# W1 kept in SBUF with a VectorE copy per block, residual added in memory, sums loaded on two queues

### What is the reference?

```python
h = h + attention(layernorm(h))
x = layernorm(h)
G = bk_green_diag(-2 + clip(x @ v_w + v_b, -3, 3) - 1j)   # forward and backward recurrence over tokens
logits = x @ gate_w + gate_b                              # 8 experts, the best 2, shares sum to 1
hid = gelu(einsum('bnd,edf->bnef', x, w1) + b1)           # 192 -> 768, each expert
y = einsum('bnef,efd->bned', hid, w2) + b2                # 768 -> 192
ffn = einsum('bne,bned->bnd', comb, y)
return h + ffn + bk_scale * (clip([G.real, G.imag]) @ out_w + out_b)
```

### What was edited?

All eight experts' W1 is loaded once into SBUF, in four transfers behind those of W2. The first expert of a block is still fetched from DRAM by its number, into buffers that attention has left (`W1A`); the second is copied by VectorE from the resident W1 into one of two such buffers (`W1B`). VectorE's work around the start of the blocks is put in another order. The residual `h` is written to the first half of `sums` in DRAM before any block, and the blocks' writes add there instead of overwriting; VectorE's own add of `h` goes. The second half of `sums` is loaded by ScalarE's queue, the first by SyncE's.

```diff
+            for k in range(4):                                   # SyncE, behind W2
+                e = slice(E // 4 * k, E // 4 * (k + 1))
+                sp.dma_start(W1[:, e, :], w1[:, e, :]).then_inc(s_w1r, 16)
...
             def load_w1(b):
                 w = b % NW
                 if b >= NW:
                     sp.wait_ge(s_h1, 4 * (b - NW + 1))
-                for k in range(2):
-                    e = nc.sync.value_load(ebi[0:1, 2 * b + k:2 * b + k + 1], min_val=0, max_val=E - 1)
-                    sp.dma_start(W1[:, w, k, :], w1[:, bass.DynSlice(e, 1), :].rearrange("p e f -> p (e f)")).then_inc(s_w1[w][k], 16)
+                e = nc.sync.value_load(ebi[0:1, 2 * b:2 * b + 1], min_val=0, max_val=E - 1)
+                sp.dma_start(W1A[w], w1[:, bass.DynSlice(e, 1), :].rearrange("p e f -> p (e f)")).then_inc(s_w1[w], 16)
...
+            sp.wait_ge(s_dr, 16)
+            by_token = sums[1:1 + P * T, :].rearrange("(p t) n -> p t n", p=P)
+            for t in range(T):
+                sp.wait_ge(s_dbr[dve_use["proj", t] % 3], read_count(dve_use["proj", t]))
+                sp.dma_start(by_token[0:ROWS[t], t, :], h[0:ROWS[t], t, :]).then_inc(s_res, 16)
...
-            for k, into in enumerate((acc, acc2)):
-                sp.dma_start(into[:, :, :], sums[SECOND * k + 1:SECOND * k + 1 + P * T, :].rearrange("(p t) n -> p t n", p=P)).then_inc(s_sld, 16)
+            sp.dma_start(acc[:, :, :], by_token).then_inc(s_sld, 16)
...
                     pool.indirect_dma_start(out=sums, out_offset=bass.IndirectOffsetOnAxis(ap=slot_row[:, b:b + 1], axis=0),
-                                            in_=ysb[:, b % 3, :], in_offset=None).then_inc(s_put[b % 3], 16)
+                                            in_=ysb[:, b % 3, :], in_offset=None, compute_op=ALU.add).then_inc(s_put[b % 3], 16)
-            pool.wait_ge(s_dr, 16)
+            pool.wait_ge(s_res, 16 * T)
             write_blocks(0, 5)
...
+            for b in range(LAST[0] - 3, LAST[0]):                # ScalarE, behind its last gelu
+                act.wait_ge(s_put[b % 3], 16 * (b // 3 + 1))
+            act.dma_start(acc2[:, :, :], sums[SECOND + 1:SECOND + 1 + P * T, :].rearrange("(p t) n -> p t n", p=P)).then_inc(s_sld, 16)
...
+            def copy_w1(b):                                      # VectorE
+                e = nc.vector.value_load(ebi[0:1, 2 * b + 1:2 * b + 2], min_val=0, max_val=E - 1)
+                if b >= 2:
+                    dve.wait_ge(s_h1, 4 * (b - 1))
+                dve.tensor_copy(W1B[b % 2], W1[:, bass.DynSlice(e, 1), :].rearrange("p e f -> p (e f)")).then_inc(s_w1b, 1)
+            dve.wait_ge(s_w1r, 64)
+            dve.wait_ge(s_eb, 1)
+            copy_w1(0)
+            (the three steps of comb, moved up from behind b1s)
...
             dve.wait_ge(s_w2, 64)
-            dve.wait_ge(s_eb, 1)
-            for b in range(2):
-                copy_w2(b)
+            copy_w2(0)
+            copy_w1(1)
+            (the copy to feats, moved here from ahead of copy_w2)
+            copy_w2(1)
...
                 if n in TURNS:
                     b = TURNS.index(n)
+                    copy_w1(b + 2)
                     copy_block(b)
                     copy_w2(b + 2)
...
             for b in range(len(TURNS) + 1, NB):
-                if b == LAST[1]:
-                    dve.wait_ge(s_sld, 32)
-                    for n in (slice(0, T - 1), slice(T - 1, T)):
-                        rows = ROWS[n.start]
-                        dve.tensor_tensor(acc[0:rows, n, :], acc[0:rows, n, :], h[0:rows, n, :], ALU.add).then_inc(s_all, 1)
+                if b + 2 < NB:
+                    copy_w1(b + 2)
                 copy_block(b)
                 if b + 2 < NB:
                     copy_w2(b + 2)
-            dve.wait_ge(s_all, 2)
+            dve.wait_ge(s_sld, 32)
             dve.tensor_tensor(acc[:, :, :], acc[:, :, :], acc2[:, :, :], ALU.add).then_inc(s_all, 1)
...
                 for k in range(2):                               # TensorE, hidden(b)
-                    pe.wait_ge(s_w1[w][k], 16 * (b // NW + 1))
+                    if k == 0:
+                        pe.wait_ge(s_w1[w], 16 * (b // NW + 1))
+                    else:
+                        pe.wait_ge(s_w1b, b + 1)
```

More of the change, by code:

```diff
@@ L70, in vit_block @@
         vmask = const("vmask")
-        early = sb("early", [P, NW * 2 * FW + E * FM * D])
+        early = sb("early", [P, E * FW + E * FM * D])
         pT = sb("pT", [P, CK, N + D])
@@ L184, in vit_block @@
         bk = sb("bk", [R, D])
-        W1 = early[:, 0:NW * 2 * FW].rearrange("p (w k f) -> p w k f", w=NW, k=2)
-        W2 = early[:, NW * 2 * FW:].rearrange("p (e m n) -> p e m n", e=E, m=FM)
+        W1 = early[:, 0:E * FW].rearrange("p (e f) -> p e f", e=E)
+        W1A = [buf[:, :, :].rearrange("p a n -> p (a n)")[:, 0:FW] for buf in (q, aT, a1T)]
+        W1B = [buf[:, :, :].rearrange("p a n -> p (a n)")[:, 0:FW] for buf in (fT, xT)]
+        assert NW == len(W1A)
+        W2 = early[:, E * FW:].rearrange("p (e m n) -> p e m n", e=E, m=FM)
         W2B = vrep[:, :, :].rearrange("p b n -> p (b n)")[:, 0:2 * FM * D].rearrange("p (k m n) -> p k m n", k=2, m=FM)
@@ L288, in vit_block @@
         s_sct = sem("tokens_scattered")
-        s_w1 = [[sem(f"hidden_weights_landed{i}_{k}") for k in range(2)] for i in range(NW)]
+        s_w1 = [sem(f"hidden_weights_landed{i}") for i in range(NW)]
+        s_w1r = sem("all_hidden_weights_landed")
+        s_w1b = sem("second_hidden_weights_copied")
         s_w2b = sem("second_output_weights_copied")
@@ L304, in vit_block @@
         s_dr = sem("sums_cleared")
+        s_res = sem("residual_written")
         s_row = sem("slot_rows_ready")
@@ L1005, in _ @@
             dve.tensor_copy(vrev[:, :].rearrange("p (b s) -> p b s", b=B), vrow[:, :].rearrange("p (b s) -> p b s", b=B)[:, :, ::-1]).then_inc(s_vrc, 1)
+            def copy_w1(b):
[6 more added lines that the diff above has]
+            copy_w1(0)
+            for k in range(2):
+                route(dve.tensor_tensor(comb[:, k, :, :], oh[:, k, :, :], xk[:, k, :, SHARE:SHARE + 1].broadcast_to([P, T, E]), ALU.mult))
+            dve.tensor_tensor(comb[:, 0, :, :], comb[:, 0, :, :], comb[:, 1, :, :], ALU.add).then_inc(s_cb, 1)
             route(dve.tensor_scalar(ebm[:, :], ebf[:, :], float(E - 1), None, ALU.min))
@@ L1012, in _ @@
             dve.tensor_reduce(b1s[:, :, :], b1p[:, :, :, :], AX_X, ALU.add).then_inc(s_b1s, 1)
-            for k in range(2):
-                route(dve.tensor_tensor(comb[:, k, :, :], oh[:, k, :, :], xk[:, k, :, SHARE:SHARE + 1].broadcast_to([P, T, E]), ALU.mult))
-            dve.tensor_tensor(comb[:, 0, :, :], comb[:, 0, :, :], comb[:, 1, :, :], ALU.add).then_inc(s_cb, 1)
             def copy_block(b):
@@ L1031, in copy_block @@
                 dve.tensor_scalar(ysb[:, b % 3, :], ps[:, 4 + b % 2, 0:D], xg[:, b, SHARE:SHARE + 1], None, ALU.mult).then_inc(s_yc, 1)
-            dve.wait_ge(s_ct, 1)
-            dve.wait_ge(s_set, filled("feats"))
-            dve.tensor_copy(feats[0:E, :], psf[0:E, 4 * 512:4 * 512 + N]).then_inc(s_ctc, 1)
             def copy_w2(b):
@@ L1044, in _ @@
             dve.wait_ge(s_w2, 64)
-            dve.wait_ge(s_eb, 1)
-            for b in range(2):
-                copy_w2(b)
+            copy_w2(0)
+            copy_w1(1)
+            dve.wait_ge(s_ct, 1)
+            dve.wait_ge(s_set, filled("feats"))
+            dve.tensor_copy(feats[0:E, :], psf[0:E, 4 * 512:4 * 512 + N]).then_inc(s_ctc, 1)
+            copy_w2(1)
             dve.memset(det[:, 0, :], 0.0)
@@ L1107, in _ @@
                     copy_w2(b + 2)
-            dve.wait_ge(s_all, 2)
+            dve.wait_ge(s_sld, 32)
             dve.tensor_tensor(acc[:, :, :], acc[:, :, :], acc2[:, :, :], ALU.add).then_inc(s_all, 1)
-            dve.wait_ge(s_all, 3)
+            dve.wait_ge(s_all, 1)
             for t in range(T):
@@ L1373, in hidden @@
                 w = b % NW
+                weights_of = W1A[w], W1B[b % 2]
                 def sums_of(f, k, c):
@@ L1389, in hidden @@
                             at = P * f + HP * c
-                            pe.matmul(sums_of(f, k, c), W1[:, w, k, at:at + HP], XT[:, b % 2, 1 - f // 3, HP * k:HP * k + HP], start=(b >= 2 and k == 0 and f % 3 == 0), stop=False)
+                            pe.matmul(sums_of(f, k, c), weights_of[k][:, at:at + HP], XT[:, b % 2, 1 - f // 3, HP * k:HP * k + HP], start=(b >= 2 and k == 0 and f % 3 == 0), stop=False)
                 for k in range(2):
@@ L1396, in hidden @@
                                 at = F + P * n + HP * c
-                                ins = pe.matmul(sums_of(3 * a + n, k, c), W1[r, w, k, at:at + HP], XT[r, b % 2, a, HP * k:HP * k + HP], start=False, stop=(k == 1 and n == 2))
+                                ins = pe.matmul(sums_of(3 * a + n, k, c), weights_of[k][r, at:at + HP], XT[r, b % 2, a, HP * k:HP * k + HP], start=False, stop=(k == 1 and n == 2))
```

### What did one profiled run look like?

One profiled execution on the slowest core, in us unless ns is written; L12 is line 12 of the kernel. 1 busy time (PEld: TensorE's weight loads), 2 busy tenths in 40 slices (PEclk: granted clock), 3 DMA queues, 4 the chain that ended last, 5 costly groups with the idle time before them and its releaser, 6 DMA issues.

```text
span 201.3 us, 6730 instructions
## 1 busy us (share of the span) xinstructions
PE 173.5 (86%) x2506; PEld 137.0 (68%) x2506; DVE 107.6 (53%) x381; ACT 106.0 (53%) x405; POOL 76.8 (38%) x107
## 2 busy tenths in 40 slices
PE   7999798699989798797865978699999889899973
PEld 5897595466767575575754336588888778788763
DVE  6004576755336187456585880868772845326134
ACT  2005646597876756747513101677777677765500
POOL 8902100284665764867727420003320251311200
PEclk9999999999999999999996699999999999999999
DMA  5992004769999997000001374788998888781142
GB/s 161 375 234 60 3 20 142 111 153 180 195 183 220 341 428 300 22 23 0 23 20 61 71 251 143 247 273 282 302 323 247 287 293 283 244 281 71 35 183 90
DMA packets 18799, 36.04 MB, mean 179 GB/s; under 512 B 1974, under 2 KB 13208, under 8 KB 18256
## 3 DMA queue, kind: packets, MB, share of 16 engines
q1 hardware_dynamic: 17024, 33.21, 57.2%
q0 software_dynamic: 1136, 2.02, 3.0%
q10 hardware_dynamic: 608, 0.40, 0.7%
HBM read 27.44 MB, written 8.16 MB: 177 GB/s over the span
## 4 chain that ended last, share of the span: by engine, by line
PE 42%; issue 13%; DMA 13%; DVE 11%; SPq 6%; ACT 6%; POOL 4%; ACTq 2%; DVEq 0%; POOLq 0%
PE ps L1408 7%; PE ps L1390 5%; PE ps L1274 4%; PE ps L1397 4%; DMA mid<-slots_in 4%; ACT Eb L669 3%; PE ps L1209 3%; PE ps L1257 3%; POOL Eb L561 3%; DMA early<-in_w 3%; DMA fT<-in_places 3%; DMA mid<-sums 2%; DVE mx L852 2%; PE ps L1228 2%; DMA sums<-mid,slot_row 2%
## 5 line engine op out<-in xcount | busy, mean ns | idle before, releaser
L769 ACT ACTIVATE mid<-ps,b1s 128x64 f32<-128x64 f32 x156 | 33.2, 354 | 1.7 <-PE ps L1397 1.7
L561 POOL TENSOR_TENSOR Eb<-Eb,rs 128x400 f32<-128x400 f32 (+2 forms) x23 | 20.2, 879 | 35.2 <-DVE rs L879 35.1
L612 POOL DMA_INDIRECT sums<-mid,slot_row x11 | 12.9, 1174 | 46.6 <-DVE mid L1031 45.4
L1408 PE MATMUL ps<-early,mid 128*64 x156 | 28.1, 330 | 0.0
L1410 PE MATMUL ps<-vrep,mid 128*64 128x192 f32 x156 | 28.1, 331 | 0.0
L1408 PEld LDWEIGHTS ps<-early,mid 128*64 128x64 f32 x156 | 20.3, 137 | 4.7 <-issue 2.3
L669 ACT ACTIVATE Eb<-ps,mx 128x100 f32<-128x100 f32 (+1 forms) x60 | 19.8, 345 | 5.9 <-DVE mx L852 3.0
L1390 PE MATMUL ps<-XT,early 128*64 128x64 f32 x624 | 21.0, 223 | 2.0 <-DMA early<-in_w 2.0
L1390 PEld LDWEIGHTS ps<-XT,early 128*64 128x64 f32 x624 | 20.6, 138 | 3.0 <-DMA early<-in_w 2.5
L852 DVE TENSOR_REDUCE mx<-ps 128x4 f32<-128x400 f32 (+2 forms) x23 | 13.4, 583 | 16.6 <-PE ps L1209 10.3
L758 ACT ACTIVATE XT<-ps 128x256 f32<-128x256 f32 x13 | 5.0, 383 | 30.5 <-PE ps L1366 29.1
(11 more groups left out here) (206 smaller groups left out, 370.1 us busy)
## 6 DMA issues: line engine op xcount, KB each, us to landing
early<-in_w SPq DMA_DIRECT2D x26, 576.0 KB, 5.4
early<-in_w SPq DMA_DIRECT2D x4, 1152.0 KB, 12.1
slots_in<-zero SPq DMA_DIRECT2D x1, 3977.0 KB, 26.3
pT<-in_patches SPq DMA_DIRECT2D x6, 392.0 KB, 6.9
sums<-zero SPq DMA_DIRECT2D x1, 1152.0 KB, 28.4
mid<-slots_in SPq DMA_DIRECT2D x22, 48.5 KB, 3.5
mid<-sums SPq DMA_DIRECT2D x2, 480.0 KB, 4.0
vrep<-values SPq DMA_DIRECT2D x2, 384.0 KB
```

Of the source, the lines that this page charges most:

```text
L561: pool.tensor_tensor(e, e, rs[0:m, i % NE_, 0:nh, None].broadcast_to([m, nh, w]), ALU.mult).then_inc(s_pr, 1)
L612: pool.indirect_dma_start(out=sums, out_offset=bass.IndirectOffsetOnAxis(ap=slot_row[:, b:b + 1], axis=0), in_=ysb[:, b % 3, :], in_offset ...
L769: act.activation(hT[:, b % 2, f, HP * k:HP * k + HP], ps[:, 2 * (b % 2) + f // 3, c:c + HP], ACT.Gelu_apprx_tanh, bias=b1s[:, 2 * b + k, f ...
L1408: one = pe.matmul(ps[0:HP, 4 + b % 2, 0:D], hT[:, b % 2, f, 0:HP], W2[:, bass.DynSlice(e, 1), f, :].rearrange("p e n -> p (e n)"), start=( ...
```

### What were the times without the change?

| | |
|---|---|
| time, median of 3 | 204.34 us (204.2 to 205.09) |
| the profiled execution | 203.18 us, span 201.3 us |
| TensorE, VectorE, ScalarE, GpSimd busy | 86%, 53%, 53%, 38% of the span |
| granted TensorE clock from 120 us on | 1.00 of full speed |
| the chain that ended last, by engine | PE 42%, issue 13%, DMA 13%, DVE 11% |
| moved by DMA | 36.04 MB, of it W1: 26 loads of 576 KB |
| `outputs` of blocks 5 to 10 begin, in the chain | 155.44, 161.11, 166.90, 172.40, 177.64, 182.88 us |
| first two scan steps on VectorE begin | 128.59, 129.09 us |
| DMA moved in 75 to 80 us and in 95 to 100 us | 300 GB/s and 20 GB/s |

### What was expected?

The prediction saw TensorE busy in most of the 13 blocks, VectorE becoming a co-limiter, and a transfer chain at the end. Terms -1.0 (end), -1.3 (gaps, faster transfers), +0.5 and +0.5 gave about -1.3: 203.0 us, range 199.8 to 206.2.

### Did it help?

New time over old: 0.970, so faster.

The changed kernel took 198.68 us (median of 4, 198.0 to 202.92) beside 204.72 us of the kernel before (204.2 to 208.49): a ratio of 0.970, 95% interval 0.964 to 0.976. About 6 us went, where 1.3 us were forecast. Executions of one kernel differ by some per cent, and every ratio here compares the quick ones of both kernels.

What follows compares the result with a forecast made beforehand.

Steps and rivals of the forecast that it cites:

- gaps and faster transfers: In the 13 blocks: fewer waits and quicker transfers without the second expert's W1 fetch, 1.3 us less.
- TensorE's pace: In the 13 blocks: TensorE's pace is 5.2 to 5.8 us per block.
- The earlier start: Ahead of the blocks: an earlier start of 1.4 us, set with removed waits against the added copies.
- VectorE as a co-limiter: Until the scan ends: VectorE needs 5.1 us per block; seven copies (7.7 us) meet about 5 us of removed waits.
- The scan's end: VectorE's scan during the blocks: its end moves from 161.36 to 162 or 163 us.
- The copy behind the backward scan: Ninth copy, behind the backward scan's transfer: TensorE loses about 0.5 us, up to 2 if that stays slow.
- The end: Chain after the last blocks: residual add and copy's wait leave it, about 2 us less, 1 given back to adding writes.
- The early load of all W1: During attention: loading all W1 (4.6 MB) may cost 0.5 us.

### Why was the prediction right in direction and wrong in size?

The main cause of the gain is that the second expert's W1 no longer streams in for each block. With that stream cut from the kernel before, for all blocks but the first three, and nothing else changed (the later blocks then compute with another block's weights), the ratio was 0.972 (0.959 to 0.985); with the stream alone put back into the changed kernel, it was 1.002 (0.994 to 1.010). From the step at which the experts' numbers are ready to the end, the traces gain 3.9 us (88.2 to 84.3 us). The change with its new end undone (the residual written to memory, the adding writes and the second queue) gains 3.4 (88.2 to 84.8). The new end alone gains 1.6 (88.2 to 86.7), of which 1.1 lie in the end and the rest goes with fewer stops in that trace; together they give less than the sum. Untraced, the share is not settled: with the new end undone the ratio was 1.002 in one group and 0.988 (0.973 to 1.003) in another, and the new end alone measured 1.036, which stays unexplained.

The forecast was 1.3 us: 1 from the end, 1.3 from gaps and faster transfers, less 0.5 for a copy behind the backward scan and 0.5 for the early load. It had the direction right, but the largest part of the gain was not among its reasons.

- **The step that failed: TensorE's pace.** The prediction took a block's 5.2 to 5.8 us as TensorE's own pace, and so saw in an added VectorE load of 5.1 us per block only a co-limiter. The pace without the stream is 4.72 us. The rest was time in which TensorE stood still with no semaphore to wait for, always ahead of the same ten matmuls of the hidden layer: 2.49 us are listed as idle over five blocks, and the step in which they lie took 3.8 us longer there than without a stop. Those rows stood in the trace of before, as "issue", and the sum had no term for them beyond 1.3 us for all gaps and faster transfers together, for which it gave no working. Between the results of blocks 6 and 10 the gain was 2.8 us, and the four stops in that stretch had lengthened their steps by 2.9 us. A second trace of before has 1.8 us over 18.9 in that stretch and 1.9 us of stops, the new end alone 2.0 and 2.1. SyncE's pace of issuing did not set these blocks: from 155 to 190 us of before TensorE waited 0.2 us for tokens and nothing for weights.
- **What TensorE lacked: its next instructions, as far as the traces tell.** That the traffic causes the stops is shown: none in seven traces without the full second stream, some in all four with it. That it does so by delaying instruction packets is argued, from close timing: at all sixteen stops TensorE goes on 2.2 to 2.6 us behind the start of the latest packet of the profile's kind "instruction", and in none of the eleven traces does it pass that place sooner behind one. From that place to the start of the next packet 2.7 to 3.6 us pass in blocks 6 to 10 of before, and 0.5 to 1.0 in the same blocks with the stream cut. No run delayed such a packet by itself. The Trainium skill, "Trainium Architecture — The Big Picture", "The software stack", has instructions of 64 bytes, loaded into each engine's memory when the program is loaded; the size fits the 66 bytes per instruction of this profile, but its packets move while the kernel runs.
- **The earlier start: right, and larger.** VectorE's scan was to start 1.4 us earlier; it started 2.3 us earlier, counted from the experts' numbers, and block 0's result came 1.7 us earlier.
- **VectorE as a co-limiter: right, and too mild.** Block 2 was to wait for its copy about as long as for its transfer before; that wait was 0.45 us, and it became 1.93. Blocks 0 to 6 take 30.3 us, 2.1 more than before, and from about 128 to 163 us the chain of work that ended last runs through VectorE. The run without copies and without the stream shows what they hide: 27.15 us. The prediction set 7.7 us of copies against 6.4 us of removed waits and earlier start and left the 1.3 us between them out of its sum; up to block 6 the changed kernel lost 0.4. The scan's end, expected 0.6 to 1.6 us later, came 0.6 earlier, counted from the experts' numbers, since the start was earlier still.
- **The copy behind the backward scan: the charge of 0.5 us was not due.** The transfer landed after 2.6 us in place of 6.5 and VectorE did not wait for it. The hazard was real: with the stream put back, the wait was 1.90 us and cost TensorE 1.04.
- **The end: right mechanism, the saving mis-sized.** 2 us were to be saved and 1 given back to the adding writes. It gained 1.5 in the changed kernel: from the start of block 10's write to the load of the sums 3.8 us passed, 3.7 before, though GpSimd spends 1743 ns on an adding write in place of 1174. That the give-back was so small goes with the traffic: with the second stream running, adding writes took 3.9 us (the new end alone) and 5.15 us (the stream put back), overwriting ones 3.7 and 3.2 in the two traces of before. The second queue gained nothing that the trace shows: the load takes 4.87 us.
- **The early load of all W1: charged 0.5, cost nothing that shows.** From GpSimd's first step on the moments to the experts' numbers 94.0 to 96.2 us passed in the seven traces with it, and 94.0 to 96.2 in the four without.

The first pair of traces explains 3.9 of the about 6 us of the first comparison. A later pair, both taken on one chip, differs by 7.8 us over the same stretch (91.9 to 84.1), so single executions of before differ more than those of the changed kernel do (84.1 to 84.9 in three traces). In a later group the kernel before took 202.7 to 210.9 us and the changed one 199.8 to 203.7, and the stops differ between the two traces of before (2.49 and 3.36 us listed as idle), so the untraced executions probably held more of them; that is argued, and the rest stays open.

### What carries over to other kernels?

An idle gap that the profile puts down to "issue", at the same instruction of each block, is a price to be named before the engine's pace is taken for its own limit: compare a block in a quiet stretch (4.72 us here) with one under full DMA traffic. A transfer that no engine waits for long can still be dear, through what comes later beside it: here tokens (3.5 us to land, 2.6 without it), a 4.6 KB transfer on a serial chain (6.5 us, 2.6 without it) and, by the timing, instruction packets. And a copy on an engine with slack is not free while that engine also runs a serial scan: it cost 3 us here, and was worth it only since the bytes cost more.

### What did the runs show of the hardware?

TensorE stopped at a fixed place of its program in all four traces with the full second stream, with 0.16 to 1.34 us listed as idle at a time. In one of them the DMA engines were 84% busy with 273 GB/s (155 to 180 us of before); at 47% and 135 GB/s (the same window with the stream cut) it did not stop. At each of the sixteen stops it went on 2.2 to 2.6 us behind the start of a packet of kind "instruction". A scattered write that adds in DRAM cost GpSimd 1743 ns per issue in place of 1174. Until its result could be loaded, it took 3.65 to 3.93 us in four traces without the second stream, where overwriting took 3.52 to 3.82 in three, but 3.91 and 5.15 us with the stream, where overwriting took 3.68 and 3.21. A transfer of 4.6 KB from one partition row per block, in place of 576 KB, did not free SyncE: token loads then took up to 2.3 us to issue, against at most 1.3 us with the full transfer, and VectorE waited up to 5.1 us for tokens.
